# Graph network kernel: Gelu's low part and the turned rows split out of PSUM, two norms on ScalarE, softmax on 64 columns, loop unrolled

### Which function is being tuned?

```python
mask = adjacency_matrix.astype(jnp.float32) + jnp.eye(n, dtype=jnp.float32) > 0
for l in range(attn_w.shape[0]):          # 3 layers
    si = x @ attn_w[l, :d]
    sj = x @ attn_w[l, d:]
    scores = si[:, :, None] + sj[:, None, :] + attn_b[l]
    scores = jnp.where(scores >= 0, scores, 0.2 * scores)
    scores = jnp.where(mask, scores, -jnp.inf)
    attn = jax.nn.softmax(scores, axis=-1)
    agg = jnp.einsum('bij,bjd->bid', attn, x)
    h = layernorm(x + agg, g1[l], beta1[l])
    ff = jax.nn.gelu(h @ W1[l] + b1[l], approximate=False) @ W2[l] + b2[l]
    x = layernorm(h + ff, g2[l], beta2[l])
...
x = _layernorm(x + L0(x, adj)); x = _layernorm(x + L1(x, adj))   # L1: graph attention, softmax over axis 1
```

### What does the change do?

- Gelu is written twice as before, but the second copy goes back into its PSUM bank instead of into `gt`; DVE subtracts from there, and PE waits for that (`gl_ready`) before it reuses the bank. The turned rows get the same treatment: DVE, not POOL, makes `htl`, out of PSUM.
- The norms behind the mix and the MLP are applied on ScalarE; POOL makes one more small product for them. The gain of the MLP norm moves from POOL to DVE; its bias stays on POOL, now ahead of the mix deviation.
- Scores are formed 64 columns wide per tile by a matmul with `same_graph`; the mask is added by a second matmul. DVE adds, makes leaky, takes the maximum, subtracts and sums; ScalarE takes one exponential; POOL spreads and scales the probabilities to 128 columns before they are turned. Before, the inverse sum was applied with the mix.
- The loop over rounds is unrolled in the program; `gt` and `ht32` are gone.

The core of the diff (renamings of the unrolling left out):

```diff
+            def deviation(name, count):
 
                 pool.wait_ge(var_ready[name], count)
                 pool.tensor_tensor(rd[name][:], ve[name][:], half[:], ALU.pow).then_inc(dev_ready[name], 1)
...
                 pool.wait_ge(dev_ready[name], count)
                 pool.tensor_tensor(nb[name][:], nmean[name][:], rd[name][:], ALU.mult).then_inc(nb_ready[name], 1)
...
+                def probabilities():
+                    pool.wait_ge(S["sum_inverse"], upto(j.score))
+                    own_half = same_graph[:].rearrange("p (o a j) -> p o a j", o=1, a=per_tile)[:, :, :, 0]
+                    pool.tensor_tensor(rsel[:, :, :], own_half.broadcast_to([P, T, per_tile]),
+                                       ri[:].rearrange("p (t o) -> p t o", o=1).broadcast_to([P, T, per_tile]),
+                                       ALU.mult).then_inc(S["half_inverse"], 1)
...
+                    pool.tensor_tensor(
+                        pw[:, :, :].rearrange("p t (a j) -> p t a j", a=per_tile),
+                        ex[:, :, :].rearrange("p t (o j) -> p t o j", o=1).broadcast_to([P, T, per_tile, nodes]),
+                        rsel[:, :, :].rearrange("p t (a o) -> p t a o", o=1).broadcast_to([P, T, per_tile, nodes]),
+                        ALU.mult).then_inc(S["probs_done"], 1)
...
+                def spread_columns():
+                    pool.wait_ge(S["scores_in"], upto(j.score, 2))
+                    pool.tensor_tensor(sj[:, :, :], eye[:].rearrange("p (o n) -> p o n", o=1).broadcast_to(
+                        [P, T, nodes]), sc[:, j.score % 2, T:2 * T].rearrange("p (t o) -> p t o", o=1).broadcast_to(
+                            [P, T, nodes]), ALU.mult).then_inc(S["sj_ready"], 1)
...
+                def x_bias():
+                    ...
+                    pool.wait_ge(S["x_scaled"], upto(j.norm))
+                    pool.tensor_tensor(xb[:, b], xb[:, b], row_of(be2_row, j.norm), ALU.add).then_inc(S["x_ready"], 1)
...
                 gat_probabilities(j.gat_out)
-                mlp_deviation()
-                if isinstance(r, int) and r == 0 and j.s == 1:
+                if j.norm is not None:
+                    deviation("mlp", upto(j.norm))
+                if j.q == 1:
                     pool.wait_ge(S["gain_in"], 16 * 2)
-                mlp_gain()
+                x_bias()
+                spread_columns()
                 if j.mix is not None:
-                    power("mix", upto(r, j.mix))
-                mlp_bias()
+                    deviation("mix", upto(j.mix))
                 out_sum()
                 u_sum()
-                if j.mix is not None:
-                    for k in range(KD):
-
-                        pool.wait_ge(S["ht_ready"], upto(r, j.mix, KD, k + 1))
-                        pool.tensor_tensor(htl[:, j.mix % 2, k], ht32[:, k], hth[:, j.mix % 2, k].bitcast(F32),
-                                           ALU.subtract).then_inc(S["htl_ready"], 1)
-                u_deviation()
-                out_deviation()
+                if j.gat_stats is not None:
+                    deviation("u", upto_gat(j.gat_stats))
+                if j.gat_out is not None:
+                    deviation("out", upto_gat(j.gat_out))
+                h_rows()
                 gat_mask()
-                if j.mix is not None:
-                    pool.wait_ge(S["z_turned"], upto(r, j.mix, KD))
-                    gain_mult(j.mix, g1_row, S["h_scaled"])
-                    gain_add(r, j.mix, hb_row, S["h_scaled"], S["h_ready"])
-
-            slots_of(pool, slot)
+                probabilities()
...
                 act.activation(gh[:, m % 4], hid[:, m % 2], ACT.Gelu, bias=cols[:, c:c + 1])
-                if m >= 2 or not (isinstance(r, int) and r == 0 and s == 0):
-                    act.wait_ge(S["gl_ready"], upto(r, s, M, m - 1))
-                act.activation(gt[:, m % 2], hid[:, m % 2], ACT.Gelu, bias=cols[:, c:c + 1]).then_inc(
+                act.activation(hid[:, m % 2], hid[:, m % 2], ACT.Gelu, bias=cols[:, c:c + 1]).then_inc(
                     S["gelu_done"], 1)
...
+                def turned_rows(*ks):
+
+                    l = layer_of(j.mix)
+                    for k in ks:
+                        c = LAYERS * M + l * KD + k
+                        cb = c + LAYERS * KD
+                        act.wait_ge(S["z_turned"], upto(j.mix, KD, k + 1))
+                        act.activation(hth[:, j.mix % 2, k], big_k[:, k], ACT.Identity, bias=cols[:, cb:cb + 1],
+                                       scale=cols[:, c:c + 1])
+                        act.activation(big_k[:, k], big_k[:, k], ACT.Identity, bias=cols[:, cb:cb + 1],
+                                       scale=cols[:, c:c + 1]).then_inc(S["ht_ready"], 1)
...
+                def exps():
+
+                    if j.score is None:
+                        return
+                    act.wait_ge(S["shifted"], upto(j.score))
+                    if j.score >= 1:
+                        act.wait_ge(S["probs_done"], upto(j.score - 1))
+                    act.activation(ex[:, :, :], ss[:, :, :], ACT.Exp).then_inc(S["exp_done"], 1)
...
                 gelus(1)
                 ut_out()
                 if j.mix is not None:
-                    act.wait_ge(S["probs_turned"], upto(r, j.mix))
+                    act.wait_ge(S["probs_turned"], upto(j.mix))
                     act.activation(pt[:, :, :], turn[:, :, :], ACT.Copy).then_inc(S["probs_ready"], 1)
                 gelus(2)
+                mlp_norm()
                 gelus(3)
                 gat_scaled()
                 gelus(4)
+                mix_norm()
                 gelus(5)
-                ...
+                turned_rows(0)
                 gelus(6)
+                turned_rows(1)
                 gat_sums()
                 gelus(7)
                 u_norm()
                 out_norm(j.gat_out)
                 if j.mix is not None:
-                    gelu(r, j.mix, 0)
+                    gelu(j.mix, 0)
                 wh_out()
-                if j.score is not None:
-                    act.wait_ge(S["negmax"], upto(r, j.score))
-                    for t in range(T):
-                        a = act.activation(sp[:, t], sp[:, t], ACT.Exp, bias=nm[:, t:t + 1],
-                                           accum_out=rs[:, t:t + 1])
-                    a.then_inc(S["exp_done"], 1)
+                exps()
                 gat_exp()
...
                 if m == 0:
-                    pe.wait_ge(S["htl_ready"], upto(r, s, KD))
-                if m >= 2 or not (isinstance(r, int) and r == 0 and s == 0):
-                    pe.wait_ge(S["gelu_done"], upto(r, s, M, m - 1))
+                    pe.wait_ge(S["htl_ready"], upto(q, KD))
+                if m >= 2 or q > 0:
+                    pe.wait_ge(S["gl_ready"], upto(q, M, m - 1))
...
+                def pair_spread():
+                    pe.wait_ge(S["sj_ready"], upto(j.score))
+                    side_read_again()
+                    pe.matmul(pairs.rearrange("p t n -> p (t n)"), same_graph[:], sj[:, :, :].rearrange(
+                        "p t n -> p (t n)"), start=True, stop=False)
+                    if layer_of(j.score) == 0:
+                        pe.wait_ge(S["mask_ready"], upto_gat(j.score))
+                    pe.matmul(pairs.rearrange("p t n -> p (t n)"), ident_b[:], mask[:, buf_of(j.score)].rearrange(
+                        "p t n -> p (t n)"), start=False, stop=True).then_inc(S["pairs_done"], 1)
...
-            def normalise(name, y, count):
-                dve.wait_ge(dev_ready[name], count)
-                for t in range(T):
-                    a = dve.tensor_scalar(y[:, t], y[:, t], mv[name][:, t, 0:1], rd[name][:, t:t + 1],
-                                          ALU.subtract, ALU.mult)
-                a.then_inc(normed[name], 1)
...
                 def gl_part(*ms):
                     if j.mlp is not None:
                         for m in ms:
-                            dve.wait_ge(S["gelu_done"], upto(r, j.mlp, M, m + 1))
-                            wait_room(dve, r, j.mlp, m)
-                            dve.tensor_tensor(gl[:, m % 4], gt[:, m % 2], gh[:, m % 4].bitcast(F32),
+                            dve.wait_ge(S["gelu_done"], upto(j.mlp, M, m + 1))
+                            wait_room(dve, j.mlp, m)
+                            dve.tensor_tensor(gl[:, m % 4], hid[:, m % 2], gh[:, m % 4].bitcast(F32),
                                               ALU.subtract).then_inc(S["gl_ready"], 1)
 
+                def next_first():
+
+                    if j.mix is not None:
+                        dve.wait_ge(S["gelu_done"], upto(j.mix, M, 1))
+                        wait_room(dve, j.mix, 0)
+                        dve.tensor_tensor(gl[:, 0], hid[:, 0], gh[:, 0].bitcast(F32), ALU.subtract).then_inc(
+                            S["gl_ready"], 1)
...
+                def x_gain():
```

(244 more changed lines are left out.)

432 lines of the change are left out of this document (209 added, 223 removed).

### Where does the old version spend its time?

One profiled execution on the slowest core, in us unless ns is written; L12 is line 12 of the kernel. 1 busy time (PEld: TensorE's weight loads), 2 busy tenths in 40 slices (PEclk: granted clock), 3 DMA queues, 4 the chain that ended last, 5 costly groups with the idle time before them and its releaser, 6 DMA issues.

```text
span 1880.6 us, 27430 instructions
## 1 busy us (share of the span) xinstructions
PE 1512.1 (80%) x8705; PEld 1341.3 (71%) x8705; DVE 1552.4 (83%) x4130; ACT 1050.4 (56%) x2098; POOL 907.9 (48%) x523
## 2 busy tenths in 40 slices
PE   3878888879788778888788778887888888888963
PEld 2767777778777677777777667776777777777852
DVE  7799877798898877878899978878889988777775
ACT  3555555556566655555567655554666555545543
POOL 3353444544455644445455544435545556445543
PEclk8999989889899989988899989998999999898986
DMA  6100000010000010000000010001000001000001
GB/s 201 40 23 26 1 1 1 12 40 18 15 15 15 12 38 1 1 26 26 29 4 15 26 38 1 1 1 37 26 18 18 15 12 57 1 1 1 1 9 45
DMA packets 47954, 40.77 MB, mean 22 GB/s; under 512 B 18072, under 2 KB 46012, under 8 KB 47804
## 3 DMA queue, kind: packets, MB, share of 16 engines
q1 hardware_dynamic: 47804, 38.95, 6.7%
HBM read 30.56 MB, written 8.39 MB: 21 GB/s over the span
## 4 chain that ended last, share of the span: by engine, by line
DVE 37%; PE 26%; issue 18%; POOL 12%; ACT 6%; DVEq 1%; DMA 0%; ACTq 0%; SPq 0%; POOLq 0%
DVE sp L1169 9%; PE ff L699 4%; DVE gl L978 4%; DVE xb L955 4%; PE ff L701 4%; PE ff L703 4%; DVE unread L965 4%; DVE gsp L1076 3%; POOL xb L402 3%; PE hid L689 3%; PE hid L691 3%; PE hid L690 3%; POOL rd_mix L397 2%; PE big L880 2%; DVE sp L1165 2%
## 5 line engine op out<-in xcount | busy, mean ns | idle before, releaser
L699 PE MATMUL ff<-w2h,gh 128*128 128x256 f32 x1536 | 488.6, 318 | 164.2 <-DVE gl L978 126.1
L701 PE MATMUL ff<-w2l,gh 128*128 128x256 f32 x1536 | 469.3, 306 | 0.0
L703 PE MATMUL ff<-w2h,gl 128*128 128x256 f32 x1536 | 467.6, 304 | 0.0
L699 PEld LDWEIGHTS ff<-w2h,gh 128*128 128x128 f32 x1536 | 331.0, 215 | 190.7 <-DVE gl L978 184.0
L527 ACT ACTIVATE gh<-hid,cols 128x512 fp32r<-128x512 f32 x384 | 268.6, 699 | 280.1 <-PE hid L691 279.5
L701 PEld LDWEIGHTS ff<-w2l,gh 128*128 128x128 f32 x1536 | 332.2, 216 | 6.7
L703 PEld LDWEIGHTS ff<-w2h,gl 128*128 128x128 f32 x1536 | 330.7, 215 | 0.0
L689 PE MATMUL hid<-hth,w1h 128*128 128x512 f32 x768 | 324.6, 423 | 6.0 <-POOL htl L506 3.0
L530 ACT ACTIVATE gt<-hid,cols 128x512 f32<-128x512 f32 x384 | 268.6, 700 | 102.9 <-DVE gl L978 102.6
L978 DVE TENSOR_TENSOR gl<-gt,gh 128x512 fp32r<-128x512 f32 x384 | 298.1, 795 | 29.2 <-ACT gt L530 28.7
L690 PE MATMUL hid<-htl,w1h 128*128 128x512 f32 x768 | 307.4, 400 | 0.0
(11 more groups left out here) (121 smaller groups left out, 2736.1 us busy)
## 6 DMA issues: line engine op xcount, KB each, us to landing
xb<-in_x_dram SPq DMA_DIRECT2D x16, 512.0 KB, 3.9
u<-in_x_dram SPq DMA_DIRECT2D x16, 512.0 KB, 4.6
out_dram<-u SPq DMA_DIRECT2D x16, 512.0 KB, 3.2
u<-in_L_gnn_W_dram SPq DMA_DIRECT2D x3, 1024.0 KB, 8.5
wh<-in_L_gnn_W_dram SPq DMA_DIRECT2D x3, 1024.0 KB, 5.8
adj_a<-in_adj_dram SPq DMA_DIRECT2D x16, 128.0 KB, 3.1
adj_t<-in_adj_dram SPq DMA_DIRECT2D x16, 128.0 KB, 2.2
g_row<-in_L_gnn_g_dram SPq DMA_DIRECT2D x2, 384.0 KB, 9.5
```

The costliest lines, as they stand in the source:

```text
L699: pe.matmul(ff[:, t], gh[:, m % 4, n], w2h[:, l, m], start=(m == 0 and t % 2 == 0), stop=False, skip_group_check=True)
L701: pe.matmul(ff[:, t], gh[:, m % 4, n], w2l[:, l, m], start=False, stop=False, skip_group_check=True)
L703: a = pe.matmul(ff[:, t], gl[:, m % 4, n], w2h[:, l, m], start=False, stop=(m == M - 1), skip_group_check=True)
```

### How fast was the old version?

| | us |
|---|---|
| time, median of 3 runs (range) | 1884.19 (1884.04 to 1887.47) |
| span of the profiled execution | 1880.6 |
| PE busy | 1512.1 (80%) |
| DVE busy | 1552.4 (83%) |
| ACT busy | 1050.4 (56%) |
| POOL busy | 907.9 (48%) |
| chain that ended last | DVE 37%, PE 26%, issue 18%, POOL 12%, ACT 6% |

### What did the forecast say?

A loop through all engines, above PE's floor of about 26 us of matmuls, was taken to set the 36.8 us job. 2.8 - 3.8 + 3.9 - 1.6 = +1.3 us, times 48 about +60 us, gave 1940 us (1790 to 2020).

### Did it help?

Change in run time: +9.2%.

The changed kernel takes 2057.67 us (median of 4 runs, 2055.76 to 2059.36) against 1884.12 us for the kernel before in the runs beside it: ratio 1.0918, 95% interval 1.0902 to 1.0933. The span of its profiled execution is 2057.6 us against 1880.6, 177 us more.

The account below looks back on a forecast made before the run.

Parts of the forecast that it names:

- slower by 1.3 us a job: Whole kernel: net of 2.8 - 3.8 + 3.9 - 1.6 us a job, about +60 us over 48 jobs; chance of slower 0.60.
- a loop through all engines that shows as two waits of PE: Kernel before: PE waits for normalised rows and Gelu's last low parts, 153.4 and 184.0 us, 3.3 and 3.8 a job.
- +2.8 us a job: Before the turning: POOL's added work puts +4.5 us ahead of the mix norm, which falls from 4.2 to 2.5 us.
- that wait goes, -3.8 us: Second MLP product: with the masked maximum off DVE, PE's wait for Gelu's last low parts goes, -3.8 us a job.
- the wait for the exponentials comes, +3.9 us: Job's end: DVE waits for exponentials before Gelu's low part, next scores and the sum with ff PE needs, +3.9 us.
- lighter DVE work gives back 2.8 us each, 1.6 averaged: In 28 of 48 jobs, those with graph-attention work, DVE is nearly full; less work there saves some 2.8 us each.
- The way to the other side: Rival: DVE's load (1552 us busy) paces the 28 graph-attention jobs; 4 us less in each gives 1770 us; chance of faster 0.36.

### Why was the prediction half right: the direction and the two waits, not the size?

The main cause of the measured 177 us is the order of work on two engines, not the new operations. With the mix deviation put ahead of the bias row of x on POOL, the changed kernel takes 1813.96 us instead of 2057.67. With the pair scores put ahead of the sum of the exponentials on DVE it takes 1928.27, with both 1715.36, which is 9.1% faster than the kernel before. Neither order was in the kernel before: there POOL had the mix deviation ahead of the bias row, and DVE did not end a job with a sum of exponentials. So the new operations in a better order are a gain, and the two places in the order turn it into a loss of 9.2%.

Point by point, the forecast being 1940 us (1790 to 2020), slower by 1.3 us a job:

- *The kernel before is set by a loop through all engines that shows as two waits of PE.* Right. Both kernels wait at the same two places, the turning (PE's transposes of the normalised rows) and the second product of the MLP, for 296.8 us before and 386.2 after, and the two moves together, which took 248 us of these waits out of the changed kernel, shortened it by 342 us.
- *POOL now does the bias add and the spread columns before the mix deviation, +4.5 us, less 1.7 by a shorter norm: +2.8 us a job.* Right in mechanism and nearly in size: variance to turning grew by 2.5 us a job (5.6 to 8.1), and in a job read in the trace the deviation begins 4.7 us after its input is there (914.77 to 919.49 us), behind another job's bias row and the spread columns. SBUF — State Buffer, of the Trainium skill, says under "SBUF: two separate sides" that VectorE and GpSimd share one pair of ports by an exclusive lock. The trace before agrees: a mix norm on DVE that met two additions on POOL took 5.48 us for its four tiles (2.42, 2.49, 0.40 and 0.40), where the MLP norm took 1.39. ScalarE's norm took 2.07 us with an addition of POOL beside it from 920.74 to 923.09.
- *DVE's masked maximum, slowed by POOL, held up the last low parts of Gelu; that wait goes, -3.8 us; the wait for the exponentials comes, +3.9 us.* Both happened and cancelled as forecast, at a smaller size: PE's wait for the low part fell from 126.1 to 7.0 us (-2.5 a job), its wait for the sum with ff rose from 38.1 to 160.1 us (+2.5 a job). The 3.8 was taken from the row of the weight loads (184.0 us), which puts the whole wait under the low part; the row of the matmuls divides it. After the change the weight loads still show 180.6 us under the low part, though PE's matmuls now wait for the sum.
- *In the 28 of 48 jobs with graph-attention work DVE is nearly full, and lighter DVE work gives back 2.8 us each, 1.6 averaged.* This step failed in size, and it is one of the two that did. Between the first and the last turning 21 periods carry such work, not 28 (that of the last four groups falls behind the last turning), and they grew by 2.4 us where the other 26 grew by 4.2: 1.8 us less in each of 21, or 0.8 averaged over all jobs. Whether DVE's lighter load is what saved the 1.8 is not shown. It did not show in every such job. The windows from one turning to the next, of the kernel before (first fence) and after (second), in a job without graph attention (the 20th and the 21st period) and in the 27th period, whose growth is among the largest (us, busy time of PE, PEld, DVE, ACT, POOL, then the granted clock, as a share):

```profile
718.00:752.40 34.40, 28.98 (x169) 25.83 (x169) 26.95 (x68) 18.42 (x35) 15.21 (x8) 0.90 0.00 1
978.20:1019.90 41.70, 36.24 (x209) 32.51 (x209) 39.90 (x121) 28.37 (x61) 23.79 (x15) 0.91 0.05 17
```
```profile
846.90:885.20 38.30, 29.88 (x168) 26.32 (x168) 20.36 (x57) 20.02 (x33) 11.39 (x10) 0.90 0.00 1
1085.10:1132.30 47.20, 38.68 (x207) 33.87 (x207) 34.42 (x110) 29.36 (x59) 18.56 (x18) 0.86 0.05 15
```

  DVE was busy for 39.9 of 41.7 us there and lost 5.5 us of that work, and yet the job grew by 5.5 us; the period before it grew by 0.5 us. The graph-attention stages stand in the same loop, and meet the two new waits as well.
- *What the sum left out: PE's own busy time, put at nothing without a reason.* This is the other step that failed. A job without graph attention was forecast at 2.8 - 3.8 + 3.9 = +2.9 us and grew by 4.2. PE's waits in it grew by 2.8, near the forecast; the other 1.4 is PE's matmuls themselves taking longer. Over the whole span PE's busy time rose by 63.2 us (1512.1 to 1575.3), 1.3 a job. The new matmuls of the scores are 20 us of that (L855 and L859, three a job in the trace, 53.0 us busy, against 32.9 for the four transposes a job that they replace), the transposes behind the longer wait for the norm another 20 (69.3 to 89.6 us); the mean granted clock fell from 0.904 to 0.884.
- *The sum as measured.* The measured 3.7 us a job (177 over 48) is 2.4 above the forecast: 0.8 for the smaller gain in the jobs with graph attention, 1.2 for the larger loss in every job, nearly all of it PE's busy time, and 0.4 for the two ends of the program (14.3 us ahead of the first turning, 4 behind the last).
- *The way to the other side, DVE's load sets the pace: 1770 us.* It did not happen in the order as changed. With both moves the periods with graph attention took 36.7 us and the others 29.9, against 39.9 and 34.3 before, so the jobs with the fuller DVE did not gain more than the others.

The bank of the hidden block is now held until DVE has read it. That is at most a small cause: PE's matmuls into it waited for DVE's low parts for 10.8 us in all (L670, 9.3 and 1.5 us).

### What carries over to other kernels?

An engine that works in order delays whatever stands behind its next wait, so for each stage that is moved or added, ask what it waits for and what then stands behind it; a light and idle engine (POOL at 34%) can be the one that is late. When a change takes work off the busiest engine and the time does not fall, look for the loop: follow one period from an engine's wait back to the same wait, and price the new stages on it in series, with a term for the slower work of the engine that waits. Before a set of changes is thrown away for being slower, try the late stages in another order: two moved calls were worth 17% here.

### What did the runs show of the hardware?

A wait of TensorE cost more than its length here. In the job of the changed kernel with the 4.58 us wait before the turning, the granted clock was 1.00 (2.4 GHz) ahead of the wait, 0.50 (1.2 GHz) in the matmuls behind it, and rose again in the next window:

```profile
914.00:918.40 4.40, 4.38 (x26) 3.48 (x24) 2.36 (x9) 0.04 (x1) 1.82 (x1) 1.00 0.00 0
922.90:928.00 5.10, 5.05 (x22) 4.82 (x23) 1.98 (x3) 5.00 (x8) 3.11 (x3) 0.50 0.34 103
928.00:932.00 4.00, 4.00 (x26) 3.56 (x25) 3.35 (x6) 1.25 (x3) 1.82 (x1) 0.89 0.00 0
```

The same 8657 instructions kept PE busy for 1575.3 us at a mean granted clock of 0.884 in the changed kernel, 1488.5 us at 0.927 with the mix deviation moved ahead, and 1449.7 us at 0.961 with both moves. In a job without graph attention of the kernel with both moves the clock was granted in full and the job took 28.9 us, against 38.3 us at 0.90 in the changed kernel:

```profile
701.20:730.10 28.90, 26.65 (x168) 23.22 (x168) 19.33 (x57) 19.67 (x33) 11.76 (x11) 1.00 0.00 1
```

The transposes behind the wait for the norm took 410 ns in the mean in the changed kernel, where PE waited 219.1 us for them, and 282 with the mix deviation moved ahead and 38.5 us of waits. TensorE: Matmul & The Clock Gate, of the Trainium skill, describes under "HAM oscillation — how this bites in real kernels" this pattern of a wait in every step of a loop after which the array runs at half clock; the traces here agree in direction, with the 0.50 behind the wait and the means above.

DVE's leaky step of the softmax (L1126, 256 columns, both operands in SBUF) took 1247 ns in the mean in the changed kernel. In the kernel with both moves the 22 of them that met no work of POOL took 0.43 us in the mean, and the 26 that met some took 1.85. The sum ahead of it (L1124, as wide, one operand in PSUM) took 414 ns in the mean, and the maximum behind it (L1129, one operand, in SBUF) 0.42 us, though POOL was at work beside nearly all of the first and 21 of the second.
